# A decoder layer: local attention's sums folded into token order before one projection, and the result stored transposed

### Which function is being tuned?

```python
x = x + local_attention(layernorm(x))      # x is 1024 tokens x 128
x = x + cross_attention(ctx, layernorm(x))
x = x + moe(layernorm(x))                  # shared expert + top 2 of 8, 256 hidden

def local_attention(x):
    residual = x
    xi = rmsnorm(x @ down_w + down_b, norm1_w)             # 128 -> 64
    o1 = branch(xi[:, :32], window=10, shift=5, proj1)     # 8 heads of 4
    o2 = branch(xi[:, 32:], window=20, shift=10, proj2)
    x = residual + concatenate([o1, o2]) @ up_w + up_b     # 64 -> 128
    return x + gelu(rmsnorm(x, norm2_w) @ ffn_w1 + ffn_b1) @ ffn_w2 + ffn_b2
# branch: shifted windows, softmax(q k + bias) v, then @ proj + bias, shifted back
```

### What does the change do?

The folding now takes one position at a time and writes each position's windows with a stride of the window's length, so that PSUM holds the sums in token order, 32 channels of either branch under each other, in two overlapping places per half (PLACES). ScalarE copies them to oT, whose 65th row is one, and one product of four tiles per half with a 65-row matrix (projection times up-projection, and all biases) gives tokens directly. xcT, its adds and its transposes are gone. The transposed residual goes into the MoE's PSUM bank by transposes with accumulation ahead of the experts, the bank is copied once and stored as it is, to an output of 128 x 1024 that is transposed outside the kernel. The lists of calls of all engines are in another order, with fewer fillers (about 33 calls' worth of columns for some 46). The rest of the reordering is left out below.

```diff
+PLACES = (((0, -10, 0, 256), (1, 250, 256, 530)), ((0, 515, 530, 768), (1, 750, 768, T)))
...
+        oT = sb("oT", [DI + 1, MARGIN + T + MARGIN])
...
-            out_v = out.rearrange("o (t p) d -> (o p) t d", p=P)
-            for h in range(HALVES):
-                for t in range(TH):
-                    sp.wait_ge(x3_ready, h * TH + t + 1)
-                    sp.dma_start(out_v[:, h * TH + t, :], acc[:, h * TH + t, :]).then_inc(stored, 16)
-            sp.wait_ge(stored, 16 * NT)
+            sp.wait_ge(y_act, 1)
+            sp.dma_start(out[:, 0:CH], x1T[0][:]).then_inc(stored, 16)
+            sp.wait_ge(y_dve, 1)
+            sp.dma_start(out[0:D // 2, CH:T], x1T[1][0:D // 2, :]).then_inc(stored, 16)
+            sp.wait_ge(stored, 16 * 3)
...
-            def pu_copy():
+            def up_copy():
                 act.wait_ge(setup_ps, 2)
-                act.wait_ge(cleared, 2)
-                for b in range(2):
-                    for g in range(4):
-                        r = slice(32 * g, 32 * g + 32)
-                        act.activation(pu[b][r, g, :], ps[r, 0, 128 * b:128 + 128 * b], ACT.Copy).then_inc(pu_ready, 1)
-                act.activation(out_bias[:], ps[:, 0, 256:257], ACT.Identity,
-                               bias=cols_sb[:, V_UPB:V_UPB + 1]).then_inc(out_bias_ready, 1)
+                act.activation(up_rows[:], ps[0:DI + 1, 0, 0:D], ACT.Copy).then_inc(up_ready, 1)
...
-            def ot_copy(b, h):
-                act.wait_ge(ot_ps[b], h + 1)
-                if h:
-                    act.wait_ge(xc_ps[b], h)
-                act.activation(ot[b][:], ps[:, bank(h, 1 - b), 0:ot[b].shape[1]], ACT.Copy).then_inc(ot_ready[b], 1)
-            def xc20_copy(h):
-                br = BRANCHES[1]
-                act.wait_ge(xc_ps[1], h + 1)
-                n = br["windows"][h]
-                at = MARGIN - br["first"][h]
-                for a in range(2):
-                    src = ps[:, bank(h, 2 + a), :].rearrange("p (i c s) -> p i c s", i=2, s=br["slots"])
-                    src = src[:, :, 0:br["chunks"], 0:n]
-                    dst = xcT[:, at:at + n * br["w"]].rearrange("p (s c i) -> p i c s", c=br["chunks"], i=4)
-                    act.activation(dst[:, 2 * a:2 * a + 2], src, ACT.Identity,
-                                   bias=out_bias[:, 0:1]).then_inc(xc20_ready, 1)
+            def oT_copy(h, k):
+                act.wait_ge(rows_ps[0], h + 1)
+                act.wait_ge(rows_ps[1], h + 1)
+                n, first, a, z = PLACES[h][k]
+                if h == 1 and k == 0:
+                    act.activation(oT[C:DI, MARGIN + first:MARGIN + a], ps[C:DI, bank(h, 2 + n), 0:a - first],
+                                   ACT.Copy)
+                act.activation(oT[0:DI, MARGIN + a:MARGIN + z], ps[0:DI, bank(h, 2 + n), a - first:z - first],
+                               ACT.Copy).then_inc(oT_ready, 1)
...
-            def y_copy(h, a, z):
+            def y_copy(h, rows):
                 act.wait_ge(moe_ps, (h + 1) * EX * NC)
-                act.activation(x1T[h][:, a * P:z * P], ps[:, 2 + h, a * P:z * P], ACT.Copy).then_inc(y_ready, z - a)
-            half_copy()
+                act.activation(x1T[h][rows, :], ps[rows, 2 + h, :], ACT.Copy).then_inc(y_act, 1)
+            def y_store():
+                act.wait_ge(y_act, 2)
+                act.dma_start(out[D // 2:D, CH:T], x1T[1][D // 2:D, :]).then_inc(stored, 16)
...
-            def xc_add(h):
-                br = BRANCHES[0]
-                dve.wait_ge(xc_ps[0], h + 1)
-                dve.wait_ge(xc20_ready, 2 * (h + 1))
-                n = br["windows"][h]
-                at = MARGIN - br["first"][h]
-                for a in range(2):
-                    chunks = br["chunks"] - a
-                    src = ps[:, bank(h, a), :].rearrange("p (i c s) -> p i c s", i=2, s=br["slots"])
-                    dst = xcT[:, at:at + (n + 1) * br["w"]]
-                    for i in range(2):
-                        j = 2 * a + i
-                        d = dst[:, j:j + n * br["w"]].rearrange("p (s k) -> p k s", k=br["w"])[:, 0:4 * chunks - 3:4, :]
-                        dve.tensor_tensor(d, src[:, i, 0:chunks, 0:n], d, ALU.add).then_inc(xc_ready, 1)
             def xp_add(h, k):
                 a, z = PIECES[h][k]
                 hs = slice(h * TH + a, h * TH + z)
-                dve.wait_ge(xc_tok_ps, h + 1)
+                dve.wait_ge(xc_tok_ps, h * TH + z)
                 dve.wait_ge(xn_ready, h * TH + z)
-                src = ps[:, bank(h, 2), a * D:z * D].rearrange("p (t d) -> p t d", t=z - a)
+                src = ps[:, bank(h, k), a * D:z * D].rearrange("p (t d) -> p t d", t=z - a)
                 dve.tensor_tensor(xp[h][:, a:z, :], src, xn[:, hs, :], ALU.add).then_inc(xp_ready, z - a)
...
-            def x3_tiles(h, a, z):
-                dve.wait_ge(xf_ready, TH * (h + 1))
-                dve.wait_ge(x2_ready, TH * (h + 1))
-                dve.wait_ge(y_tok_ps, h * TH + z)
-                for t in range(a, z):
-                    g = h * TH + t
-                    dve.tensor_tensor(acc[:, g, :], ps[:, Y_BANKS[h][t], t * D:(t + 1) * D], acc[:, g, :],
-                                      ALU.add).then_inc(x3_ready, 1)
+            def y_copy(h, rows):
+                dve.wait_ge(moe_ps, (h + 1) * EX * NC)
+                dve.tensor_copy(x1T[h][rows, :], ps[rows, 2 + h, :]).then_inc(y_dve, 1)
             win_margins(1)
+            win_margins(0)
             x_moments(0)
-            win_margins(0)
             x_moments(1)
             xi_squares(0)
             xi_squares(1)
             xi_norm(0)
+            xs_begin()
             window_cols20()
+            w1_low(0)
...
-                for b in range(2):
-                    mm(ps[:, 0, 128 * b:128 + 128 * b], projT_sb[:, b, :], up_sb[:, b, :])
-                mm(ps[:, 0, 256:257], upb_sb[:], cols_sb[0:DI, V_PB:V_PB + 1]).then_inc(setup_ps, 1)
+                mm(ps[0:C, 0, 0:D], projT_sb[:, 1, 0:C], up_sb[:, 1, :])
+                mm(ps[C:DI, 0, 0:D], projT_sb[:, 0, 0:C], up_sb[:, 0, :])
+                mm(ps[DI:DI + 1, 0, 0:D], cols_sb[0:DI + 1, V_PB:V_PB + 1], upb_sb[:]).then_inc(setup_ps, 1)
...
-            def out_columns(b, h):
+            def out_rows(b, h):
                 br = BRANCHES[b]
+                w, s = br["w"], br["slots"]
                 pe.wait_ge(ox_ready[b], br["groups"] * (h + 1))
                 if h == 0:
                     pe.wait_ge(ld_late, 16)
-                s = br["slots"]
-                fold_ap = fold_sb[:, 0:64] if b == 0 else fold_sb[:, 64:96]
-                for c in range(br["chunks"]):
-                    last = mm(ps[:, bank(h, 1 - b), c * s:(c + 1) * s],
-                              ox[b][:, 4 * c:4 * c + 4, :].rearrange("p i c -> p (i c)"), fold_ap)
-                last.then_inc(ot_ps[b], 1)
-            def out_project(b, h):
-                br = BRANCHES[b]
-                s, n = br["slots"], br["chunks"]
-                pe.wait_ge(ot_ready[b], h + 1)
-                if b == 1 and h == 1:
+                    pe.wait_ge(sc_ready[1], 1)
+                else:
                     pe.wait_ge(x1_ready, TH)
                     pe.wait_ge(x1T_ready, TH)
-                if b == 0:
-                    pe.wait_ge(ot_ready[1], h + 1)
-                at = bank(h, 2 * b)
-                for i in range(4):
-                    cols = (n if i < 2 or br["w"] % 4 == 0 else n - 1) * s
-                    last = mm(ps[:, at + i // 2, (i % 2) * 256:(i % 2) * 256 + cols], pu[b][:, i, :], ot[b][:, 0:cols])
-                last.then_inc(xc_ps[b], 1)
-            def to_tokens(h):
-                pe.wait_ge(xc_ready, 4 * (h + 1))
-                pe.wait_ge(xc20_ready, 2 * (h + 1))
-                for t in range(TH):
-                    at = MARGIN + (h * TH + t) * P
-                    last = pe.transpose(ps[:, bank(h, 2), t * P:(t + 1) * P], xcT[:, at:at + P], ident)
-                last.then_inc(xc_tok_ps, 1)
+                fold_ap = fold_sb[:, 0:64] if b == 0 else fold_sb[:, 64:96]
+                start = h * br["windows"][0] * w - br["shift"]
+                for n, first, a, z in PLACES[h]:
+                    s0 = max(0, (a - start) // w if n else 0)
+                    s1 = min(br["windows"][h], -(-(z - start) // w))
+                    at = start + s0 * w - first
+                    for i in range(w):
+                        last = mm(ps[C * (1 - b):C * (2 - b), bank(h, 2 + n), at + i:at + i + (s1 - s0 - 1) * w + 1:w],
+                                  ox[b][:, i, :], fold_ap[:, s0:s1])
+                last.then_inc(rows_ps[b], 1)
+            def to_tokens(h, k):
+                a, z = (2 * k, 2 * k + 2)
+                pe.wait_ge(oT_ready, 2 * h + k + 1)
+                pe.wait_ge(cleared, 5)
+                pe.wait_ge(up_ready, 1)
+                at = bank(h, k if h == 0 else 0)
+                for t in range(a, z):
```

(159 more changed lines are left out.)

229 lines of the change are left out of this document (90 added, 139 removed).

### What did one profiled run look like?

The page is one execution under the profiler, slowest core; times in us unless marked ns, Lnnn a source line. Parts: engine busy times, 40 slices in busy tenths (PEclk is TensorE's granted clock), DMA queues, the critical chain, the costliest instruction groups (busy, mean ns, idle before and its releaser), DMA issues.

```text
span 171.5 us, 3168 instructions
## 1 busy us (share of the span) xinstructions
PE 158.3 (92%) x1124; PEld 119.6 (70%) x1129; DVE 140.6 (82%) x250; ACT 103.7 (60%) x186; POOL 48.8 (28%) x62
## 2 busy tenths in 40 slices
PE   0899999999999999799988999999999999999992
PEld 0736676557989656679964676786887878887861
DVE  3886688599996699998787985999888895999972
ACT  2122138343054357257696979796897689989641
POOL 7589995000000089600515012012415000000000
PEclk9999999999996999999999999999999999999999
DMA  5999000000000000000000009500000003841102
GB/s 148 368 306 399 13 4 0 0 6 4 0 0 0 0 4 2 0 0 0 4 0 2 2 10 272 216 0 0 2 4 0 0 0 105 257 137 31 31 0 61
DMA packets 5233, 10.23 MB, mean 60 GB/s; under 512 B 627, under 2 KB 2287, under 8 KB 4962
## 3 DMA queue, kind: packets, MB, share of 16 engines
q1 hardware_dynamic: 4902, 9.74, 17.2%
q10 hardware_dynamic: 316, 0.29, 0.6%
HBM read 9.47 MB, written 0.56 MB: 58 GB/s over the span
## 4 chain that ended last, share of the span: by engine, by line
PE 71%; DVE 15%; issue 4%; ACT 2%; POOL 2%; DMA 2%; POOLq 1%; DVEq 0%; ACTq 0%
PE ps L1530 63%; PE ps L1817 2%; DVE room L1173 2%; DMA x_sb<-in_x 2%; PE ps L1597 2%; POOL rstd L582 1%; DVE room L1180 1%; DVE sq L1225 1%; DVE st L1076 1%; POOL rstd L580 1%; POOLq L94 1%; DVE room L1358 1%; ACT sq L783 1%; DVE xcT L1210 1%; DVE room L1070 1%
## 5 line engine op out<-in xcount | busy, mean ns | idle before, releaser
L886 ACT ACTIVATE room<-ps,consts_sb 128x512 f32<-128x512 f32 x36 | 23.3, 682 | 1.2 <-PE ps L1530 0.7
L1370 DVE TENSOR_TENSOR low<-room,high 128x1024 fp32r<-128x1024 f32 (+1 forms) x20 | 22.1, 1112 | 2.3 <-ACT high L902 1.9
L902 ACT ACTIVATE high<-room 128x1024 fp32r<-128x1024 f32 (+1 forms) x20 | 19.1, 970 | 4.0 <-PE ps L1530 2.4
L580 POOL TENSOR_SCALAR rstd<-mv 128x1 f32<-128x1 f32 (+4 forms) x13 | 5.5, 425 | 44.2 <-DVE mv L1281 31.1
L1530 PE MATMUL ps<-zeros 128*128 128x512 bf16 x46 | 16.8, 467 | 0.6 <-issue 0.6
L1530 PE MATMUL ps<-xf_hi,w_hi 128*128 128x512 f32 x36 | 16.3, 452 | 0.0
L1358 DVE TENSOR_TENSOR room<-room,gates 128x1024 f32<-128x1024 f32 (+1 forms) x13 | 14.7, 1137 | 0.7 <-ACT room L886 0.7
L582 POOL TENSOR_TENSOR rstd<-rstd,minus_half 128x1 f32<-128x1 f32 (+4 forms) x18 | 14.7, 817 | 1.9
L1530 PE MATMUL ps<-high,w_hi 128*128 128x512 f32 x36 | 14.6, 406 | 0.0
L592 POOL TENSOR_SCALAR xn<-x_sb,mv,rstd 128x128 f32<-128x128 f32 x8 | 14.5, 1825 | 0.0
L1530 PE MATMUL ps<-xf_lo,w_hi 128*128 128x512 f32 x36 | 14.4, 403 | 0.0
(11 more groups left out here) (211 smaller groups left out, 376.9 us busy)
## 6 DMA issues: line engine op xcount, KB each, us to landing
gates<-gate_rows SPq DMA_DIRECT2D x12, 256.0 KB, 5.6
moe_w_sb<-in_moe_w SPq DMA_DIRECT2D x2, 1152.0 KB, 11.6
ffn_hids<-gate_rows SPq DMA_DIRECT2D x4, 256.0 KB, 3.9
pr<-in_ctx SPq DMA_DIRECT2D x1, 576.0 KB, 6.2
out<-acc SPq DMA_DIRECT2D x8, 64.0 KB, 1.6
ffn_hids<-in_bias SPq DMA_DIRECT2D x1, 434.7 KB
late_sb<-in_late SPq DMA_DIRECT2D x1, 404.0 KB, 10.7
x_sb<-in_x SPq DMA_DIRECT2D x1, 320.0 KB, 3.7
```

The source lines that it names most:

```text
L580: step(pool.tensor_scalar(dst, src, scale, eps, ALU.mult, ALU.add))
L886: act.activation(hidden_at(q), ps[:, z_bank(q), :], ACT.Gelu, bias=cols_sb[:, i:i + 1]).then_inc(moe_h_ready, 1)
L902: act.activation(split_part(high, h, e, a, z), hidden_part(h, e, a, z), ACT.Copy).then_inc(high_ready, 1)
L1370: dve.tensor_tensor(split_part(low, h, e, a, z), hidden_part(h, e, a, z), split_part(high, h, e, a, z).bitcast(F32), ALU.subtract).then_in ...
```

### How long did it take before?

| what | value |
|---|---|
| time, median of three | 170.68 us |
| span of the profiled execution | 171.5 us |
| PE / DVE / ACT / POOL busy | 158.3 / 140.6 / 103.7 / 48.8 us |
| chain that ended last | PE 71%, DVE 15%, issue 4% |
| fillers on PE (L1530, zeros) | 46 records, 16.8 us |
| PE busy, 40 to 60, 60 to 80, 80 to 100, 100 to 140 us | 19.8, 18.4, 18.6, 39.9 us |
| DVE busy in the same stretches | 16.5, 19.1, 16.2, 34.5 us |

### Did it help?

Change in run time: +2.2%.

The changed kernel takes 174.44 us (median of four, 174.17 to 175.13), the kernel before 170.55 us (median of four, 170.08 to 172.56): ratio 1.022, interval 1.015 to 1.029. It is slower by 3.9 us, not faster by 3.7; that it is slower is clear of the noise, that it is slower by more than 2% is not. Executions of the kernel before spread widely: over 33 of them 167.1 to 175.0 us, the lowest with a mean granted TensorE clock of 1.00 and the usual 170.3 us with 0.97 to 0.98. The new kernel's four lie within 1 us of each other, at 0.96 to 0.99. The execution profiled here has a span of 173.3 us, against 171.5 us. A span is 1.8 us shorter than the time, so the new kernel's profile is its slowest execution (175.1 us) and the old one's is some 3 us slower than its usual 170.3 us.

A forecast was written before the change was run, and what follows sets the result against it. The prediction took TensorE as the bound, busy 158.3 of 171.5 us, with time won only where it waits, works less or is fed late by VectorE. Terms summed to -3.7 us, giving 167.0 us, range 164.0 to 169.8 us.

The forecast's parts named there:

- The sum's base: Whole kernel: terms for start, two join halves, end and residual transposes, -0.7 - 1.3 - 1.0 - 1.0 + 0.3 = -3.7 us.
- The start: Before the first product on x: VectorE's 1.12 us clear of a margin moves ahead of x's arrival, saving about 0.7 us.
- The joins: Local attention's join: 60 small products a half replace folding, projection and strided adds; -1.3 us first half, -1.0 us second.
- The end: Last product to last store: two half copies and three stores replace four copies, four transposes and four adds, -1.0 us.
- The residual's transposes: TensorE's full stretch: the residual's eight transposes stand where four stood before, +0.3 us.
- The strongest way to the other side: 60 products at 128 ns or more, 1.5 us a half longer; lost fillers lower window-stage clock; 173 us. Slower over 2%: 0.06.
- The clock: Window stage: lost fillers lower TensorE's clock, named only within the slower case ending at 173 us, without its own size.

### Why was the prediction wrong?

The main cause of the slowdown is the new order of calls behind the first half's join (the place where the first half's attention is folded, projected and added to its input), not the new arithmetic. With the new functions and the new order up to that join, but the old order behind it, the kernel took 171.1 us (170.3 to 171.3); with the new order behind it as well, 174.4 us (174.2 to 175.1). The new functions with the old order everywhere took 171.3 us, within the noise of the kernel before (170.3 us), and the old functions in the new order 182.4 us. Of the new order, the part from the second half's join to the end costs 2.0 us (173.1 against 171.1 us with that part old), the part between the two joins 1.3 us (174.4 against 173.1). The loss is there without any fall of the clock as well: at the full clock in both, the new kernel with six fillers more took 171.8 and 171.9 us and the kernel before 167.2 and 168.5 us. In the late part ScalarE's rounding copies for the experts stood ahead of the second half's softmax; with two of them and four other calls put back the softmax of the seventh tile began 1.9 us earlier (114.0 against 115.9 us), but the kernel took 172.6 us, 0.5 us less. The other 1.5 us were not told apart.

- *The sum's base.* I summed only the pieces that the functions add or remove, and took the reordered lists as neutral, but for one clear at the start and the fillers. That is the step that failed: the lists carry 3.3 us of loss (174.4 with all new, 171.1 with those behind the first join old), and the diff showed on several engines that calls changed their order.
- *The start, -0.7 us.* The first product on x began 0.37 us earlier, the first window product 1.0 us earlier. With the front's order new and the rest old the kernel took 171.1 us, against 171.3 us with all the order old: nothing of it showed in the end.
- *The joins, -1.3 us for the first half and -1.0 us for the second.* This is the second step that failed. I took 2.83 + 3.46 us for folding and projection from a profile in which the clock was at half just there; at the full clock they took 1.90 + 2.44 us. I put the 60 small products at 5 us; they took 3.9 us in the first half and 4.15 us in the second. With the products to tokens, TensorE has 5.04 us of work in the first join and 5.38 us in the second, where the old functions have 5.00 and 5.25 us at the full clock: nothing is saved on TensorE. What got shorter is the path through the other engines, and only in the first half: from the first folding product to the residual's addition 5.2 us, against 7.3 us with the old functions in the same order at the full clock. In the second half it is 8.8 us against 8.3 us in the kernel before, and 9.5 us with the new functions in the old order. There the 40 products for branch 20 stand as one block of 2.7 us in front of cross-attention's transposes, and VectorE waits 1.9 us behind them, in place of 0.35 us.
- *The end, -1.0 us.* From the last product to the end of the span it was 3.7 us, against 4.5: -0.8 us, by two half copies of 0.6 and 0.7 us. This term held nearly.
- *The residual's transposes, +0.3 us.* They show as 0.60 us for each half against 0.60 and 1.00 us for the output's transposes before; their own cost in TensorE's full stretch was not isolated.
- *The strongest way to the other side.* It asked for products of 128 ns and a lower clock in the window stage. The products took 65 ns, so half of it did not come. The lower clock did.
- *The clock.* In all eight profiles with the new front it fell to 1.2 GHz (half of 2.4) between 17 and 20 us and stayed there for about 10 us, in one for 14, and in neither of the two with the old front. The new front leaves TensorE idle for 1.3 us at about 9.5 us, where the old one has fillers; whether that gap is the reason was not tested. A second fall came in five profiles after TensorE had stood still for about 2 of 3 us (58 to 61 us in the new kernel, the fall at 62 us). But in the kernel before the clock fell at 51.9 us, after TensorE had been busy without a gap from 42 to 50 us. The Trainium skill, in "TensorE: Matmul & The Clock Gate", section "What's actually happening", says that the clock follows how busy TensorE has been recently; the fall at 62 us agrees with it, the fall at 51.9 us does not by the profile's busy time, so what set off the falls is not shown. The slowdown does not need them. With six fillers put back in the front two executions kept the full clock and took 171.8 and 171.9 us, and the kernel before at the full clock took 167.2 and 168.5 us beside them; with the new front and the old order behind, all four executions had 0.97 and still took 171.1 us. What stays open is how much the falls add in the new kernel, which had them in all its executions. The one from 62 to 65 us, after TensorE has waited 1.7 us for VectorE in the new order between the joins, made a stretch of TensorE 1.4 us longer (3.9 against 2.5 us).

The chance of slower by more than 2% was given as 0.06. With lists rewritten on all engines that was far too sure: a new static order is a change of unknown sign, and no row of the kernel before prices it.

### What carries over to other kernels?

When a diff changes functions and reorders hand-written lists of calls, price them as two changes, and test them apart: the functions in the old lists, and the old functions in the new ones. Before a row of a profile goes into a sum, look at the clock granted in its own microseconds: the mean of 0.91 over 20 us hid that the two rows of the join stood at half. A lead in the trace counts only as far as the next block on the shared engine that grew; follow it point by point to the end before adding it to a sum. A wait in front of an instruction does not mean that the instruction stands in the wrong place: taking one of 1.4 us away by moving a call made this kernel 3.2 us slower, with a fall of the clock that moved as well.

### What did the runs show of the hardware?

A product of 128 rows, 32 weight columns and 12 to 27 moving columns in f32 took 65 ns (3.88 us over 60, two records each), less than one of 33 rows, 64 weight columns and 48 moving columns (128 ns). In the Trainium skill, "TensorE: Matmul & The Clock Gate", section "Wait — 56ns, not 53.3ns?", the start of one matmul never follows the last by less than about 25 ns; the 32 ns per record here agree, but the products of 33 rows, 32 weight columns and 24 moving columns, which go to four groups of output partitions in turn, came at 17 ns per record in both kernels (2.70 us over 160 in the new one), so for these the measurement decides.

The same instructions took 171.9 us at a mean granted clock of 1.00 and 176.8 us at 0.961, a 3% difference in time. The profiled execution of that kernel, with the lower mean, had its falls at 19 to 30 us and at 64 to 67 us. In the kernel before the executions at full clock took 167.1 to 168.5 us and the usual ones, at 0.97 to 0.98, 170.3 us. With the clock at half for the first two thirds, 16 records of a product of 128 rows, 128 weight columns and 160 moving columns in f32 took 3.46 us, and 2.44 us at the full one.
